# Softmax reciprocals laid out over the head columns by way of DRAM, a reordered run-up to the last stage, and 32 more blocks loaded ahead

### What is the reference?

```python
def attention(x, wq, bq, wk, bk, wv, bv, wo, bo):      # 16 heads of 32
    q, k, v = (heads(x @ w.T + b) for w, b in ((wq, bq), (wk, bk), (wv, bv)))
    scores = einsum('bhqd,bhkd->bhqk', q, k) * 32 ** -0.5 + sliding_window_bias
    return merge(softmax(scores) @ v) @ wo.T + bo

def ffn(x, weight, bias):
    w_scale = mean(abs(weight))
    q_weight = sign(weight) * (abs(weight) > 0.5 * w_scale)
    i_scale = max(abs(x)) / 127.0                      # over the whole tensor
    q_input = clip(round(x / i_scale), -128, 127)
    return q_input @ q_weight.T * w_scale * i_scale + bias

x = x + attention(layernorm(x), ...)
x = x + ffn(layernorm(x), ...)
```

### What does the change do?

In the loop, the reciprocals of four slots are collected in one tile of 128 rows by 16, which TensorE turns once per quad of slots; ScalarE copies the result, one DMA writes it to DRAM (into rows of the output that are overwritten later), and another reads it back repeated over the 32 partitions of each head. VectorE normalises a little later in the slot, after two maxima and a copy, and ScalarE splits the result later. The last quad goes by GpSimd and TensorE instead. Ahead of the last stage, the last output unit takes the terms that need only the high part first, most of the peak's computation is done before the last block, and warm(n), n transposes of the identity into an unused bank, is put in at three places. The SBUF of the K, Q and V weights is used again for 32 blocks of x, loaded during the last chunk; the bias matmul of each block comes last.

```diff
-Y_IN = 18
-Y_FLAT = 8
+Y_WIDE, Y_FLAT = 32, 8
+Y_IN = Y_WIDE + 18
+Y_WIDE_SLOTS = {1: range(0, 5), 2: range(5, 10), 3: range(10, 16)}
...
+WARM_ATT, WARM_OUT, WARM_PEAK = 12, 26, 25
...
-        PT_W = HG * WIN + P
+        PT_W = HG * WIN
...
-        inv_sum = sb("inv_sum", [P, 2, HG], F32)
-        spread = sb("spread", [P, 2, HG, DH], F32)
+        inv_sum = sb("inv_sum", [P, HG, JOIN], F32)
+        inv_wide = sb("inv_wide", [P, JOIN * P], F32)
+        inv_rows = sb("inv_rows", [P, P], F32)
...
+        with ExitStack() as early:
+            xt_hi = early.enter_context(nc.sbuf_tensor("xt_hi", [P, KT, CHUNK], F32R))
+            xt_lo = early.enter_context(nc.sbuf_tensor("xt_lo", [P, KT, CHUNK], F32R))
+            for m in "qkv":
+                w_hi[m] = early.enter_context(nc.sbuf_tensor(f"w{m}_hi", [P, KT, D], F32R))
+                w_lo[m] = early.enter_context(nc.sbuf_tensor(f"w{m}_lo", [P, KT, D], F32R))
+        y_wide = sb("y_wide", [P, Y_WIDE, D], F32)
...
+        y_homes = ((y_wide, Y_WIDE), (x_in, CB), (late, Y_IN - Y_WIDE - CB - Y_FLAT), (late_t, Y_FLAT))
...
+        QUADS = BLOCKS * GROUPS // JOIN
+
+        def sums_turned(n):
+
+            return n // JOIN if n % JOIN == 0 and n > 0 else None
...
+            def spread_sums(k):
+                sp.wait_ge(inv_copied, k)
+                flat = out_rows[(k - 1) * P:(k - 1) * P + JOIN * HG * P // D, :].rearrange("a d -> (a d)")
+                sp.dma_start(flat.rearrange("(j p) -> j p", p=P), inv_rows[0:JOIN * HG, :]).then_inc(inv_out, 16)
+                sp.wait_ge(inv_out, 16 * k)
+                sp.wait_ge(att_done, k - 1)
+                wide_rows = flat.rearrange("(h c) -> h c", h=HG).unsqueeze(1).to_broadcast([HG, DH, JOIN * P])
+                sp.dma_start(inv_wide[:, :], wide_rows).then_inc(inv_spread, 16)
...
+                for s in range(SLOTS):
+                    if sums_turned(c * SLOTS + s):
+                        spread_sums(sums_turned(c * SLOTS + s))
...
+                            if q == 1:
+                                sp.wait_ge(unit_done, unit_in(c, first, last, 5)[2] + 1)
+                                sp.wait_ge(w_sums, 1)
+                            for p in Y_WIDE_SLOTS.get(q, ()):
+                                load_y(p)
                             if q == CB - 1:
                                 sp.wait_ge(w_total, 1)
                                 sp.dma_start(bias_f[:, :], bf.partition_broadcast(P)).then_inc(bf_loaded, 16)
                                 sp.wait_ge(w_ternary, KT)
-                                for p in range(CB // 2):
+                                for p in range(Y_WIDE // 2, (Y_WIDE + CB) // 2):
...
-            def repeat(n, parity):
-
-                pool.wait_ge(inv_done, n + 1)
-                pool.wait_ge(turned, count((n - 1) * HG))
-                hold(pool)
-                nc.gpsimd.tensor_copy(spread[:, parity, :, :], inv_sum[:, parity, :].unsqueeze(2).to_broadcast([P, HG, DH])
+            def end_repeat(g):
+
+                pool.wait_ge(inv_done, BLOCKS * GROUPS - JOIN + g + 1)
+                nc.gpsimd.tensor_copy(end_spread[:, g, :, :], inv_sum[:, :, g].unsqueeze(2).to_broadcast([P, HG, DH])
                                       ).then_inc(spread_done, 1)
...
+            def keep_sums(k):
+                act.wait_ge(inv_turned, k)
+                act.wait_ge(inv_out, 16 * (k - 1))
+                nc.scalar.copy(inv_rows[0:JOIN * HG, :], o_bank[0:JOIN * HG, 0:P]).then_inc(inv_copied, 1)
...
-                    if s % GROUPS == 1 and not (first and q == 0):
-                        att_split(c * CB - 1 + q, (q + 1) % 2, previous_out(c, first, last, q))
                     if has_previous:
                         copy_even(n - 1, 1 - parity, 0, keys_before)
                     exponential(n, parity, 0, keys)
+                    if sums_turned(n):
+                        keep_sums(sums_turned(n))
                     if x_in_slot(s, last) is not None:
                         x_split(c, x_in_slot(s, last), unit_in(c, first, last, s - 1)[2])
                     exponential(n, parity, 1, keys)
                     if has_previous:
                         copy_even(n - 1, 1 - parity, 2, keys_before)
+                    if s % GROUPS == 1 and not (first and q == 0):
+                        att_split(c * CB - 1 + q, (q + 1) % 2, previous_out(c, first, last, q))
...
+            act.wait_ge(spread_turned, 1)
+            act.wait_ge(att_done, QUADS - 1)
+            nc.scalar.copy(inv_wide[:, :], banks[1][:, :]).then_inc(spread_kept, 1)
...
                 lo, hi = keys[0] * P, keys[1] * P
-                if h == HG - 1:
-                    hi = WIN + P
                 nc.vector.tensor_copy(probs_t[:, n % JOIN, h * WIN + lo:h * WIN + hi], t_bank[1][:, lo:hi]).then_inc(out_dve, 1)
 
             def invert(n, parity):
                 dve.wait_ge(exp_done, (n + 1) * HG)
-                nc.vector.reciprocal(inv_sum[:, parity, :],
+                if n % JOIN == 0:
+                    dve.wait_ge(inv_turned, n // JOIN)
+                nc.vector.reciprocal(inv_sum[:, :, n % JOIN],
                                      row_sum[:, parity * HG:(parity + 1) * HG]).then_inc(inv_done, 1)
...
             def normalise(k):
                 b, g = k * JOIN // GROUPS, k * JOIN % GROUPS
                 dve.wait_ge(pv_done, k + 1)
-                dve.wait_ge(out_dve, (k + 1) * JOIN * DVE_COPIES)
+                if k + 1 < QUADS:
+                    dve.wait_ge(inv_spread, 16 * (k + 1))
+                else:
+                    dve.wait_ge(spread_kept, 1)
                 nc.vector.tensor_tensor(att[:, b % 2, g:g + JOIN, :],
                                         o_bank[:, g * P:(g + JOIN) * P].rearrange("p (g r) -> p g r", r=P),
-                                        probs_t[:, :, HG * WIN:PT_W], ALU.mult).then_inc(att_done, 1)
+                                        inv_wide[:, :].rearrange("p (g r) -> p g r", r=P), ALU.mult).then_inc(att_done, 1)
...
-                    if joined(n):
-                        normalise(n // JOIN - 1)
                     if has_previous:
                         invert(n - 1, 1 - parity)
                     maximum(n, parity, 0, keys)
                     maximum(n, parity, 1, keys)
                     if has_previous:
                         copy_odd(n - 1, 1 - parity, 1, keys_before)
+                    if joined(n):
+                        normalise(n // JOIN - 1)
...
+            dve.wait_ge(x1_rstd, CHUNKS)
+            early = slice(1, BLOCKS)
+            nc.vector.tensor_tensor(peak[:, 0, early], stats[:, early, 2], stats[:, early, 0], ALU.subtract).then_inc(tail, 1)
+            nc.vector.tensor_tensor(peak[:, 1, early], stats[:, early, 0], stats[:, early, 3], ALU.subtract).then_inc(tail, 1)
+            dve.wait_ge(tail, 2)
+            nc.vector.tensor_tensor(peak[:, 0, early], peak[:, 0, early], peak[:, 1, early], ALU.max).then_inc(tail, 1)
+            dve.wait_ge(tail, 3)
+            nc.vector.tensor_tensor(peak[:, 1, early], peak[:, 0, early], rstd1[:, early], ALU.mult).then_inc(tail, 1)
+            dve.wait_ge(tail, 4)
+            nc.vector.tensor_reduce(small[:, 4:5], peak[:, 1, early], AX_X, ALU.max).then_inc(tail, 1)
+
+            final = x1_stat[:, 0, 0, :]
             finish_out(0, 0, BLOCKS - 1, last_unit)
-            x1_stats(0, 0, BLOCKS - 1, last_unit)
+            dve.wait_ge(unit_free, last_unit + 1)
+            nc.vector.bn_stats(bn_x1[:, 1, :], x_res[:, 1, :]).then_inc(x1_bn, 1)
+            dve.wait_ge(x1_bn, 2 * BLOCKS - 1)
+            nc.vector.bn_aggr(final[:, 0:2], bn_x1[:, 1, :]).then_inc(x1_done, 1)
+            nc.vector.tensor_reduce(final[:, 3:4], x_res[:, 1, :], AX_X, ALU.min).then_inc(x1_bn, 1)
             dve.wait_ge(x1_done, BLOCKS)
-            nc.vector.tensor_copy(stats[:, BLOCKS, :], x1_stat[:, 0, 0, :]).then_inc(stat_kept, 1)
-
-
+            dve.wait_ge(x1_bn, 2 * BLOCKS)
+            nc.vector.tensor_tensor(small[:, 10:11], final[:, 0:1], final[:, 3:4], ALU.subtract).then_inc(last_peak, 1)
+            dve.wait_ge(last_peak, 1)
+            nc.vector.scalar_tensor_tensor(out=small[:, 11:12], in0=final[:, 2:3], scalar=final[:, 0:1],
+                                           in1=small[:, 10:11], op0=ALU.subtract, op1=ALU.max).then_inc(last_peak, 1)
+            dve.wait_ge(last_peak, 2)
+            dve.wait_ge(tail, 5)
+            dve.wait_ge(x1_rstd, CHUNKS + 1)
+            nc.vector.scalar_tensor_tensor(out=wide, in0=small[:, 11:12].to_broadcast([P, P]),
+                                           scalar=rstd1[:, BLOCKS:BLOCKS + 1], in1=small[:, 4:5].to_broadcast([P, P]),
+                                           op0=ALU.mult, op1=ALU.max).then_inc(peak_wide, 1)
+            nc.vector.tensor_copy(stats[:, BLOCKS, :], final).then_inc(stat_kept, 1)
...
-                if h == HG - 1:
-                    pe.wait_ge(spread_done, n + 1)
```

(111 more changed lines are left out.)

### Where does the old version spend its time?

The page is one execution under the profiler, slowest core; times in us unless marked ns, Lnnn a source line. Parts: engine busy times, 40 slices in busy tenths (PEclk is TensorE's granted clock), DMA queues, the critical chain, the costliest instruction groups (busy, mean ns, idle before and its releaser), DMA issues.

```text
span 1605.0 us, 45138 instructions
## 1 busy us (share of the span) xinstructions
PE 1570.7 (98%) x16278; PEld 1234.1 (77%) x16289; DVE 1158.1 (72%) x3597; ACT 1151.8 (72%) x3084; POOL 684.6 (43%) x787
## 2 busy tenths in 40 slices
PE   8999999999999999999999999999999999998698
PEld 7778888787787888777777888778777888786354
DVE  5767777686767767686777768776776767678587
ACT  5677777767776776777777676767777777776487
POOL 5544353545445353444535354443535344333100
PEclk9999999999999999999999999999999999999799
DMA  6210212121111202111121202102120111000498
GB/s 219 65 48 28 74 41 67 35 74 48 48 54 47 74 29 66 48 54 48 47 74 42 70 32 74 47 28 74 48 74 34 61 41 41 29 28 28 158 399 310
DMA packets 59002, 116.48 MB, mean 73 GB/s; under 512 B 5160, under 2 KB 5280, under 8 KB 58784
## 3 DMA queue, kind: packets, MB, share of 16 engines
q1 hardware_dynamic: 58784, 113.59, 20.8%
HBM read 79.96 MB, written 33.62 MB: 71 GB/s over the span
## 4 chain that ended last, share of the span: by engine, by line
PE 94%; ACT 2%; DVE 1%; issue 1%; POOL 1%; DMA 0%; SPq 0%; POOLq 0%; DVEq 0%; ACTq 0%
PE bank L1180 22%; PE bank L1086 15%; PE bank L1088 15%; PE bank L1087 14%; PE bank L1165 11%; PE bank L1199 10%; PE bank L1288 4%; PE bank L1184 2%; PE bank L1278 1%; PE bank L1285 1%; ACT queries_hi L671 0%; ACT kq L673 0%; DMA probs_t<-in_L_attn_wk_dram 0%; POOL x_in L593 0%; ACT probs L720 0%
## 5 line engine op out<-in xcount | busy, mean ns | idle before, releaser
L720 ACT ACTIVATE probs<-probs,neg_max 128x384 f32<-128x384 f32 (+1 forms) x1024 | 609.9, 599 | 7.0 <-DVE neg_max L934 5.5
L934 DVE CUSTOM_DVE_ANT_0 probs<-bank,mask 128x384 f32<-128x384 f32 (+1 forms) x1024 | 509.3, 535 | 55.5 <-PE bank L1165 47.5
L1180 PE MATMUL bank<-ident,probs 128*128 128x128 f32 x2944 | 420.8, 278 | 6.8 <-ACT probs_t L713 3.5
L1180 PEld LDWEIGHTS bank<-ident,probs 128*128 128x128 f32 x2944 | 332.0, 141 | 97.2 <-issue 52.7
L713 ACT COPY probs_t<-bank 128x384 f32<-128x384 f32 (+1 forms) x512 | 237.3, 463 | 215.3 <-PE bank L1180 204.6
L920 DVE COPY probs_t<-bank 128x384 f32<-128x384 f32 (+2 forms) x512 | 312.2, 610 | 91.8 <-PE bank L1184 88.9
L585 POOL COPY spread<-inv_sum 128x128 f32<-128x128 f32 x256 | 74.8, 292 | 634.1 <-DVE inv_sum L924 456.2
L720 ACT ACTIVATION_READ_ACCUMULATOR probs<-probs,neg_max 128x1 f32 x1024 | 194.6, 190 | 0.0
L1199 PE MATMUL bank<-probs_t,v 128*32 128x128 f32 x5888 | 175.3, 275 | 0.8 <-ACT probs_t L713 0.8
L1199 PEld LDWEIGHTS bank<-probs_t,v 128*32 128x32 f32 x5888 | 157.6, 110 | 24.0 <-issue 22.7
L942 DVE TENSOR_TENSOR att<-bank,probs_t 128x512 f32<-128x512 f32 x64 | 44.3, 692 | 174.8 <-PE bank L1199 173.1
(11 more groups left out here) (138 smaller groups left out, 2994.2 us busy)
## 6 DMA issues: line engine op xcount, KB each, us to landing
x_res<-in_L_attn_x_dram SPq DMA_DIRECT2D x65, 256.0 KB, 2.7
out_dram<-x_res SPq DMA_DIRECT2D x64, 256.0 KB, 2.0
out_dram<-v SPq DMA_DIRECT2D x32, 512.0 KB, 6.9
x_in<-in_x_turned_dram SPq DMA_DIRECT2D x15, 1024.0 KB, 5.5
x_row<-in_L_attn_x_dram SPq DMA_DIRECT2D x57, 256.0 KB, 2.9
ternary<-out_dram SPq DMA_DIRECT2D x15, 512.0 KB, 4.1
probs<-out_dram SPq DMA_DIRECT2D x12, 512.0 KB, 6.1
probs_t<-out_dram SPq DMA_DIRECT2D x12, 512.0 KB, 6.2
```

Of the source, the lines that this page charges most:

```text
L720: nc.scalar.activation(probs[:, j, cols], probs[:, j, cols], ACT.Exp, bias=neg_max[:, j:j + 1], scale=-1.0, accum_out=row_sum[:, j:j + 1]) ...
L934: nc.vector.tensor_tensor_reduce(out=probs[:, j, cols], in0=scores[h][:, cols], in1=mask[:, cols], scale=-SCALE, scalar=FAR, op0=ALU.add, ...
L1180: last = nc.tensor.transpose(t_bank[h % 2][:, j * P:(j + 1) * P], probs[:, parity * HG + h, j * P:(j + 1) * P], ident[:, :])
```

### What were the times without the change?

| | before |
|---|---|
| time, median of 3 | 1607.4 us |
| profiled execution: own time, span | 1606.76 us, 1605.0 us |
| TensorE busy (matmul) | 1570.7 us, 98% |
| VectorE, ScalarE, GpSimd busy | 1158.1, 1151.8, 684.6 us |
| share of the chain that ended last | PE 94%, ACT 2%, DVE 1% |
| transposes of the repeated reciprocals (L1184) | 256 |
| granted TensorE clock over the span | 0.993 |

### What was expected?

The prediction took TensorE as the bound where the change acts (busy 1570.7 of 1605 us). From 1607.4 us it took 24 for the loop and 7 for the run-up and last stage, giving 1576 us, range 1567 to 1590.

### Did it help?

Run time went up by 0.97%.

The change made the kernel slower: 1622.6 us (median of four runs, 1619.6 to 1626.0) against 1607.2 us, a ratio of 1.0097 with a 95% interval of 1.0085 to 1.0109. The profiled execution took 1625.98 us (span 1623.9), 18.9 us longer in span than the one of before; it is the slowest of the four, so its rows show some 3 us more loss than the median. The forecast was 1576 us.

What follows compares the result with a forecast made beforehand.

Steps and rivals of the forecast that it cites:

- 256 transposes less and 64 more: Attention loop: one transpose fewer per slot saves 35 us, 64 of packed sums add 9; net 26 us, 24 expected.
- the two transfers: Loop, per quad: issued mid-slot, data needed some 8 us later, small transfers land in 2 to 4 us, so they hide.
- The rival that the prediction named: Loop: broadcast lands after VectorE's normalisation needs it, 1.0 us stall in 64 quads, about 1640 us; slower given 0.06.
- the run-up gains 7 us: Before and into the last stage: output unit 3 us, VectorE chain 1.3, first two blocks 2, bias up to 1; 7 in all.
- the fillers: Ahead of the last stage: filler transposes keep most of the clock; with the output unit's shorter wait, 3 us.
- the later bias matmul: Last stage: moving the bias matmul later gives up to 1 us, counted within the 7 us.
- 32 blocks fewer to load: Last stage: TensorE is busy 73.5 of 74 us, so fewer blocks to load gain next to nothing.

Runs made afterwards that it cites:

- the reciprocals alone: Against the kernel before, only the reciprocals by DRAM with the later normalisation and split; run-up, last stage and loads ahead as before: 1614.1 us, ratio 1.0035.
- the rest alone: Against the kernel before, only the reordered run-up, filler transposes, bias matmul last and 32 blocks loaded ahead; reciprocals and normalisation as before: 1607.5 us, ratio 1.0001.

### Why was the prediction wrong?

The prediction was 1576 us, and the kernel took 1622.6 us, against 1607.2 before. The work that it counted off TensorE did come off. The main cause of the slowdown is that VectorE's normalisation waits for the reciprocals on their way through DRAM (23.4 us); the new places of two operations in the slot cost another 18.2 us, and two terms of the run-up and the last stage were mis-sized.

- **That 256 transposes less and 64 more (63, in fact) are worth 24 to 26 us: right.** With the normalisation fed from a tile that is always there and with the old order in the slot, the loop was 25.4 us ahead of before by quad 61 of 64.
- **That the two transfers "should hide": wrong, and the main cause of the slowdown.** With every transfer still issued but no wait for the broadcast, the kernel took 1599.2 us, 23.4 us less than the change. The prediction set "2 to 4 us" for each landing, taken from the page's plain loads. The twelve broadcasts on the chain of the change took 4.7 to 6.8 us, as they use only a part of the transfer engines; divided into four transfers each, nothing else changed, the kernel took 1609.3 us. The prediction also took the regular slot of 5.8 us as the measure, while at the three ends of sequences a slot takes 5.2 us, and it took every transfer as alone in the queue. In the last chunk an 8 KB write stood behind five loads of 512 KB and took 6.7 us instead of 1.4. The rival that the prediction named (a late broadcast, a stall of 1.0 us in each quad, 64 us) was the right mechanism with the wrong size: VectorE waited in 22 of 64 quads, 25.1 us in all, and after the stall of the quad at the third end the clock fell too (0.51 granted for 6.3 us). The prediction gave it 0.06, though no row of before showed the landing time of such a round trip.
- **That the normalisation and ScalarE's split can move within the slot for nothing: wrong; the prediction has no term for it.** With the old order restored on top of the missing wait the kernel took 1581.0 us against 1599.2, 18.2 us less. Which of the two moves costs was not tried apart; the rows point to the split. ScalarE had idle time at the start of the slot, where it split the attention output, and none in the middle, where the change puts the split. It then frees the query and key units' bank late, and the output unit begins 1.13 us instead of 0.75 after its transposes. ScalarE is busy for 71% of the span and yet not free at every point of its order. By the rows the 18.2 us can't be had with the round trip as it is: in the old order the data would have 1.9 and 4.0 us to land in the two quads read, and it needs 4.7 us or more.
- **That the run-up gains 7 us: right only with free queues.** Without the 32 blocks loaded ahead it gained 7.9 us, with them 3.2 us, as the last block's store then lands in 9.8 us instead of 2.2, the last stage needs its tile, and by then the clock has fallen (0.52 granted in the first blocks, 1.00 without the wide loads). The clock ahead of the stage was kept, as forecast for the fillers: from 1514 to 1519 us, with the end of the last output unit in it, the granted clock was 1.00, where it had been 0.56.
- **That the later bias matmul gives up to 1 us: wrong in sign.** It costs the last stage 3.8 us (84.1 to 84.3 us from the third block on wherever it comes last, 80.3 us wherever it comes first). By the rows, it had in front filled TensorE's time until the copied block was there.
- **That 32 blocks fewer to load gain next to nothing in the stage: right,** the stage takes 80.3 us with and without them. What they cost elsewhere was not seen: the whole change without them took 1611.1 us, 11.5 us less.

With the reciprocals alone the kernel took 1614.1 us and with the rest alone 1607.5 us, beside 1607.2; the 8 us that only the sum loses are the wide loads in the way of the reciprocals' transfers (quads 62 and 63 took 51.5 us with both and 41.5 us without the wide loads). With the wait gone, the order of before and the bias matmul first, the kernel took 1577.7 us, within 2 us of the forecast; but that kernel gets rid of the wait by multiplying by another tile, so it bounds what a round trip that hides would give, and the nearness is in part luck: its run-up gained 3 us where the forecast had 6 before the bias, and its loop 26 where it had 24.

The Trainium skill bears on both parts of the transfer's lateness. The page "DMA: Bandwidth & Descriptors", section "Rules for kernel authors", states that an outermost dimension of size c < 16 "confines the whole DMA to at most c engines"; the outermost dimension here is the four heads. The trace agrees: such a broadcast moved about 100 GB/s at a busy share of 0.2. The same page's section "Queues, rings and completion order" states that on each transfer engine "descriptors are consumed in ring order". The trace agrees in that the small write issued behind five large loads took 6.7 us to land, against 1.4.

### What carries over to other kernels?

A round trip through DRAM that replaces on-chip work costs two landings in a row, so set it against the shortest slot in which it must hide (here 5.2 us against 5.8), behind the fullest queue that it can meet, and with the landing time of a transfer of its own shape. When work moves within an engine's order, look at what stands behind it there: work moved out of idle time into a busy stretch delays every later buffer that the engine frees. Try two changes alone and together: here the halves lost 7 and 0 us, and the sum 15.

### What did the runs show of the hardware?

A broadcast of 256 KB from 8 KB of DRAM, four rows each to 32 partitions, took 4.7 to 6.8 us to land in the twelve cases on the chain of the change, while a plain load of 256 KB in the same kernel takes 2.7 us (median). The transfer rates during such a broadcast (1495 to 1501 us after the change, in 40 slices: busy share of the transfer engines in tenths, and GB/s) show that it is narrow: issued at 1495.14, it moves data for some 3 us, at a low rate throughout.

```profile
DMA  0000000003211222222222222220100000000000
GB/s 0 0 0 0 0 0 0 0 0 41 41 55 55 96 109 109 96 109 109 82 109 96 109 109 96 109 109 27 55 27 0 0 0 0 0 0 0 0 0 0
```

Some 100 GB/s at 2 tenths busy is what about four of 16 engines would move, by an estimate that takes the 397 GB/s at a busy share of 1.05, from 1525 to 1531 us, as all of them. As four transfers of 64 KB each lands in 2.0 us (median), and the last of four landed 3.4 us after the issue of the first.

A transfer queues behind those issued before it: an 8 KB write landed in 1.4 us with no load ahead of it and in 6.7 us behind five loads of 512 KB, and a 256 KB store in 2.2 us and in 9.8 us.

The kernels that wait for such a broadcast also vary more from run to run: the change spread over 6.4 us and the reciprocals alone over 13.5, the two kernels of the same work without the wait over less than 2 us. What varies was not looked into.
